# Final layernorm of a one-layer transformer: two portions and one expert's rows go from ScalarE to VectorE

## The edit

Portions 6 and 7 are normalised by VectorE with a `tensor_scalar` (multiply by the reciprocal root, add the shift) in place of ScalarE's activation. Portion 5 gets a root group of its own. The roots and scales move to other places between the blocks of the last expert's up product. The last expert's rows are also normalised by VectorE. The small constant `eps` is set inside VectorE's linked chain, and its own semaphore is gone.

```diff
-    GROUP_ENDS = (0, 2, 5, NCH)
+    GROUP_ENDS = (0, 2, 5, 6, NCH)
+    DVE_ROWS_FROM = 6
...
         for n in range(NCH):
-            sp.wait_ge(ln_done, (n + 1) * TPC)
+            if n < DVE_ROWS_FROM:
+                sp.wait_ge(ln_done, (n + 1) * TPC)
+            else:
+                sp.wait_ge(ln_by_dve, (n - DVE_ROWS_FROM + 1) * TPC)
             sp.dma_start(out_by_partition[:, tiles_of(n), :], sums[:, tiles_of(n), :]).then_inc(stored, 16)
...
 # ScalarE, in relu(e) of the last expert, after its relu of block j
+                elif j == 0:
+                    root(2)
+                    normalise(3)
+                elif j == 2:
+                    normalise(4)
                 elif j == 4:
-                    root(2)
-                else:
-                    normalise((3, 4, None, 5)[j // 2])
+                    root(3)
+                    normalise(5)
-        act.wait_ge(w_step, 1)
+        act.wait_ge(w_step, 2)
...
-        normalise(6)
-        normalise(7)
         late_root(LATE, 0, ST)
         for s in range(ST):
             late_normalise(LATE, s)
         for s in range(ST):
             late_root(EX - 1, s, s + 1)
-            late_normalise(EX - 1, s)
 
     def vector(dve):
-        dve.memset(eps[:, :], EPS).then_inc(eps_done, 1)
...
+        link(dve.memset(eps[:, :], EPS))
...
+        def normalise(n):
+            dve.wait_ge(shift_done, group_of(n) + 1)
+            for at in range(n * TPC, (n + 1) * TPC):
+                dve.tensor_scalar(sums[:, at, :], sums[:, at, :], rstd[:, at:at + 1], shift[:, at:at + 1], ALU.mult,
+                                  ALU.add).then_inc(ln_by_dve, 1)
+
+        def late_normalise(e, s):
+            at = e - LATE
+            dve.wait_ge(late_sh, at * ST + s + 1)
+            dve.wait_ge(late_ready, at * ST)
+            dve.tensor_scalar(late_out[at][:, s, :], ye[e % 2][:, s, :], late_rstd[:, at, s:s + 1],
+                              late_shift[:, at, s:s + 1], ALU.mult, ALU.add).then_inc(late_ready, 1)
...
                 late_scales(EX - 1, s, s + 1)
+                late_normalise(EX - 1, s)
...
 # VectorE, in relu(e), after its relu of block j
                 if e == EX - 1 and j < 4:
+                    if j == 1:
+                        scales(2)
                     statistics(6 + j // 2)
                 elif e == EX - 1 and j == 5:
-                    scales(2)
+                    scales(3)
+                    normalise(6)
+                    normalise(7)
```

More of the change, by code:

```diff
@@ L1627, in expert_programs @@
     sums_in = t["x_in"]
-    eps_done = sem("last_eps_done")
     st_done = sem("last_stats_done")
@@ L1633, in expert_programs @@
     shift_done = sem("last_shift_done")
-    ln_done = sem("last_ln_done")
+    ln_done = sem("last_ln_done_by_act")
+    ln_by_dve = sem("last_ln_done_by_dve")
     stored = sem("stored")
@@ L1801, in scalar @@
                     keep_rows(n)
-                act.wait_ge(eps_done, 1)
                 act.activation(warm[:, :], eps[:, :], ACT.Sqrt)
```

## What the kernel has to compute

```python
def _layernorm(x, axis=-1, eps=1e-05):
    m = jnp.mean(x, axis=axis, keepdims=True)
    v = jnp.var(x, axis=axis, keepdims=True)
    return (x - m) / jnp.sqrt(v + eps)

# _L0_ffn_ref, after the routing: inputs (cap 512, 7 experts, 256)
h = jax.nn.relu(jnp.einsum('ceh,ehi->cei', inputs, experts_inter))
out = jnp.einsum('cei,eih->ceh', h, experts_out) * in_w[..., None]
combined = jnp.zeros_like(x_flat).at[used_idx].add(out.reshape(-1, hidden))
combined = combined + x_flat * (noop_w * noop_mask)[:, None]

x = _layernorm(x + _L0_attn_ref(x, ...), axis=-1)
x = _layernorm(x + _L0_ffn_ref(x, ...), axis=-1)
```

## Where the time went without the edit

| what | before |
|---|---|
| time, median of 3 (lowest, highest) | 1085.12 us (1083.78, 1085.55) |
| span of the profiled execution | 1081.5 us |
| TensorE busy | 1028.6 us (95%) |
| VectorE busy | 433.7 us (40%) |
| ScalarE busy | 822.0 us (76%) |
| GpSimd busy | 304.2 us (28%) |

### Its profile

One profiled execution on the slowest core, in us unless ns is written; L12 is line 12 of the kernel. 1 busy time (PEld: TensorE's weight loads), 2 busy tenths in 40 slices (PEclk: granted clock), 3 DMA queues, 4 the chain that ended last, 5 costly groups with the idle time before them and its releaser, 6 DMA issues. The chain is left out here.

```text
span 1081.5 us, 38394 instructions
## 1 busy us (share of the span) xinstructions
PE 1028.6 (95%) x16944; PEld 677.8 (63%) x16944; DVE 433.7 (40%) x1016; ACT 822.0 (76%) x833; POOL 304.2 (28%) x454
## 2 busy tenths in 40 slices
PE   9999899999999999999999999999997399999995
PEld 6555666566576574875665756857586246666664
DVE  5778243453252332225434623323257611111173
ACT  3664899999999999999999999999976164221154
POOL 3333022122112121112221521211340245555432
PEclk9999999999999999999999999999999589999998
DMA  6665312221211121112231121220209246444572
GB/s 198 212 202 169 99 50 83 61 64 56 71 53 54 50 56 40 52 40 75 88 117 58 48 78 51 56 55 25 85 12 297 50 128 175 118 118 116 130 281 101
DMA packets 76554, 104.74 MB, mean 97 GB/s; under 512 B 13774, under 2 KB 62556, under 8 KB 76380
## 3 DMA queue, kind: packets, MB, share of 16 engines
q1 hardware_dynamic: 65852, 87.94, 26.2%
q0 software_dynamic: 6080, 9.06, 4.0%
q10 hardware_dynamic: 4448, 5.19, 1.6%
HBM read 66.49 MB, written 31.48 MB: 91 GB/s over the span
## 5 line engine op out<-in xcount | busy, mean ns | idle before, releaser
L999 ACT ACTIVATE prob<-ps 128x1536 f32<-128x1536 f32 (+4 forms) x504 | 664.6, 1469 | 24.2 <-PE ps L955 22.8
L955 PE MATMUL ps<-q_stack,k_stack 99*32 99x128 bf16 (+18 forms) x8390 | 448.4, 303 | 10.6 <-ACT prob L999 8.7
L979 PE MATMUL ps<-prob,v_head 128*32 128x128 f32 (+7 forms) x7228 | 446.2, 339 | 0.7 <-DVE prob L1010 0.7
L955 PEld LDWEIGHTS ps<-q_stack,k_stack 123*32 123x32 bf16 (+3 forms) x8390 | 238.9, 96 | 176.5 <-ACT prob L999 106.8
L979 PEld LDWEIGHTS ps<-prob,v_head 128*32 128x32 f32 x7228 | 252.3, 109 | 66.2 <-issue 4.7
L1010 POOL TENSOR_TENSOR prob<-prob,near_bias 128x128 f32<-128x128 f32 x256 | 125.4, 493 | 529.9 <-ACT prob L999 529.6
L1010 DVE TENSOR_TENSOR prob<-prob,near_bias 128x128 f32<-128x128 f32 x256 | 83.5, 333 | 430.0 <-ACT prob L999 429.9
L1028 DVE RECIPROCAL o_rec<-o_den 128x128 f32<-128x128 f32 x128 | 112.9, 921 | 0.6
L1700 PE MATMUL ps<-xeT,w 128*128 128x512 f32 x224 | 100.1, 605 | 0.8 <-ACT xeT L1731 0.7
L1777 ACT ACTIVATE hT<-ps 128x512 f32<-128x512 f32 x28 | 16.7, 596 | 109.4 <-PE ps L1700 109.3
L1714 PE MATMUL ps<-w,hT 128*128 128x256 f32 x448 | 97.9, 379 | 0.0
(11 more groups left out here) (171 smaller groups left out, 601.8 us busy)
## 6 DMA issues: line engine op xcount, KB each, us to landing
qk_parts<-split SPq DMA_DIRECT2D x32, 384.0 KB, 3.0
w<-L_ffn_experts_inter_dram SPq DMA_DIRECT2D x7, 1024.0 KB, 6.0
w<-n_L_ffn_experts_out_dram SPq DMA_DIRECT2D x7, 1024.0 KB, 9.5
q_stack<-qk_parts SPq DMA_DIRECT2D x31, 192.0 KB
k_stack<-qk_parts SPq DMA_DIRECT2D x31, 192.0 KB
z_rows<-v SPq DMA_DIRECT2D x8, 516.0 KB, 9.2
heads<-o_out SPq DMA_DIRECT2D x128, 32.0 KB, 2.4
v<-in_L_attn_x_dram SPq DMA_DIRECT2D x8, 512.0 KB, 6.1
```

The costliest lines, as they stand in the source:

```text
L955: mm = pe.matmul(ps[k:k + keys, SLOT_BANKS * (c % 2) + bank, col:col + z - a], k_st[n % STACKS][0:rows, kb * P + k:kb * P + k + keys], q_s ...
L979: mm = pe.matmul(ps[32 * g:32 * g + 32, 6 + n % 2, column:column + width * times], vh[n % 2][:, kb, :], moving, start=g not in begun, stop ...
L999: act.activation(prob[:, c % RING, 0:at + z - a], ps[:, bank:bank + SLOT_BANKS, :].rearrange("p c n -> p (c n)")[:, 0:at + z - a], ACT.Exp ...
```

## A guess before measuring

The prediction took a chain of stores, not TensorE, to bound the kernel's end: last store 4.4 us sooner, GpSimd near 1061.6 us, then 15.5 us to 1077.1, 4.4 us gained. Forecast 1080.7 us, range 1079.3 to 1083.0.

## On the chip

The kernel needs nearly the same time, 0.38% less.

| | before | changed |
|---|---|---|
| time, median of 4 runs beside each other | 1085.34 us (1083.78 to 1085.67) | 1080.53 us (1080.13 to 1084.32) |
| ratio, with 95% interval | 1 | 0.9962 (0.9947 to 0.9978) |
| a second comparison on another occasion, 18 and 7 runs | 1086.01 us | 1082.79 us, ratio 0.9966 (0.9951 to 0.9980) |
| span of the profiled execution | 1081.5 us | 1082.5 us |
| from the start of the last up product to the end of the span | 38.97 us | 35.75 us |

What follows compares the result with a forecast made beforehand.

Steps and rivals of the forecast that it cites:

- I had summed 4.4 us: End of the kernel: GpSimd starts near 1061.6 us, the 15.5 us chain ends near 1077.1 us, 4.4 us gained.
- VectorE has room for eight normalisations: VectorE, free 1054.06 to 1056.80 us: eight tensor_scalars of 0.3 to 0.4 us end near 1057.2; TensorE needs its relu later.
- the last store is issued 4.4 us earlier: Last portion's store: issued at 1061.58 us before; VectorE's normalisations ending near 1057.2 us bring it 4.4 us sooner.
- GpSimd then starts 4.4 us earlier: GpSimd's first scatter, at 1066.00 us before, follows the earlier last store and starts near 1061.6 us.
- The stores land sooner after the last issue, not later: Landing of the last three stores: following each other closely, they may cost some tenths of a microsecond.
- expert 5's first row block, which I had taken to be ready in time: Expert 5's rows on ScalarE: they follow earlier too, since ScalarE is free for them from 1055.7 us.
- 15.5 us with no slack: GpSimd's start to the span's end: eight scatters and two landings, 1066.00 to 1081.5 us before, length carried over unchanged.
- 4.9 us before it would set the end: Expert 6's last row block: ready at 1073.13 us against GpSimd's last scatter at 1078.01, margin 4.9 us.
- the last expert's rows on VectorE are worth little: Expert 6's last row block: VectorE's own normalisation saves it some 0.3 us, so it stays just behind the chain.

## Review

### Why the prediction was right, and where its sum was off

I had predicted 1080.7 us, between 1079.3 and 1083.0; the measured medians are 1080.53 us and, on another occasion, 1082.79 us. The direction and the mechanism are right: an earlier last store lets the stores of the corrected rows start earlier. The agreement of the first median to 0.2 us is partly chance: what the change does to the end of the kernel is 3.2 us in the traces, and I had summed 4.4 us. The ratios, 0.9962 and 0.9966, stand for about 4 us, and 3.2 us lies within their intervals.

Places below are in microseconds from the start of the last expert's up product. A scatter is GpSimd's indirect store of one block of 128 rows; its landing is the time from its issue until its data are in DRAM.

The main cause is that the last portion is stored 4.5 us earlier. The kernel ends in a chain: all eight portions stored, then four scatters of expert 5's rows, their landing, four scatters of expert 6's rows, their landing. Before, ScalarE normalised portions 5, 6 and 7 in one piece behind its last relu, so the last store was issued at 19.05 us, and the first scatter came at 23.47 us. In the changed kernel the last store is issued at 14.55 us, the first scatter comes at 19.36 us, and the end at 35.75 us in place of 38.97 us. With the new root groups and portions 6 and 7 on VectorE, but the last expert's rows on ScalarE, the ratio was 0.9961 (0.9948 to 0.9974), all of the gain. The new root groups alone, which let ScalarE normalise portion 5 ahead of its last relu, also gave all of it: 0.9964 (0.9952 to 0.9977), last store at 17.08 us. The move of portions 6 and 7 without the new root groups was not tried.

Point by point:

- The step that VectorE has room for eight normalisations was right. They took 2.67 us in a row (estimated 0.3 to 0.4 us each), and the products of TensorE kept their 14.07 and 13.98 us.
- The step that the last store is issued 4.4 us earlier was right (4.50 us). That GpSimd then starts 4.4 us earlier was nearly right, 4.11 us, but two errors cancel in it. The stores land sooner after the last issue, not later (SyncE's wait for them is 2.4 us in place of 3.2): before, a 16 KB packet of instructions fell into the last store, and in the changed kernel it does not. The first scatter is then held back 1.17 us by expert 5's first row block, which I had taken to be ready in time. With that block's statistics taken earlier the first scatter moved on from 19.36 to 18.19 us.
- The step "15.5 us with no slack" from the first scatter to the end is the term that was mis-sized. It measures 16.4 us in the changed kernel. The part that grew is from the fourth scatter to the fifth: 5.1 us against 4.2 us before. There GpSimd waits for expert 5's rows to land, and a 16 KB packet of instructions, 25.0 us after the start of the last up product, occupies one of the 16 DMA engines for 1.5 us (the packet's time is 6.2% of the 16 in a stretch of 1.5 us); the last three of the scatter's 48 packets begin as it ends. With 32 instructions added at the end of TensorE's work the packet was gone from that stretch, and the step fell to 3.27 us. The 4.2 us of before were no undisturbed value either: a packet from 28.69 to 29.75 us held up the same landing there. The chain had slack as well: with the first scatter held back by 0.98 us the end stayed (35.65 us).
- I had given the last row block 4.9 us before it would set the end, from its being ready to the start of the last scatter. Where the last scatter did wait for it, it followed 1.5 us behind (row block 30.41 us, scatter 31.88 us). So the last scatter could come only 3.6 us earlier than the 35.48 us of before, and not 4.4 us. With the instruction packet out of the way it came at 31.89 us and the end at 35.12 us.
- That the last expert's rows on VectorE are worth little was right: alone they gave a ratio of 0.9997 (0.9986 to 1.0008).
- What I missed is that VectorE wasn't needed. With the new root groups and all rows on ScalarE the kernel took 1082.21 us. The first scatter is 1.5 us later there, and the same instruction packet swallows the difference: it holds up packets of the third scatter, and the fifth starts at 28.48 us against 28.53 us.

The Trainium skill, "Runtime: NRT & Kernel Launch", section "Instruction fetch mechanics", says that each engine's instruction memory is refilled in blocks of 16 KiB by DMA, and that such fetches are mostly hidden. The size agrees with the larger instruction packets of this trace. Hidden it is for TensorE, whose last down product took 13.98 us with the packet at 25.0 us and without it; but it delays another engine's transfer, by 0.9 us before and 1.8 us in the changed kernel, measured against the 3.27 us without it. "DMA: Bandwidth & Descriptors" in the Trainium skill, section "Why a DMA increments its semaphore by 16 and not by 1", says that only the full count of 16 means that all data has landed; that agrees with the fifth scatter, which started 1.2 to 1.3 us after the last packet of expert 5's scatters, late or not, in every profile.

The final landing, from the issue of the last scatter to the end, was 2.91 to 3.96 us over all 13 profiles. The span always ended 0.8 to 1.1 us after the last packet of the last scatter, and what differs is how late that packet is: 2.1 to 3.0 us after the issue. In the four longest (2.49, 2.66, 2.97 and 3.02 us) packets left over begin as an instruction packet of 8 KB ends. No run moved these small packets alone.

Three things stay open. What sets the places of the instruction packets was not found. That each delayed packet shared its DMA engine with the instruction packet is inferred from their times and numbers. And once the last scatter waits for its row block (normalised by VectorE), it starts about 1.5 us after that block is ready, while the first one followed its row block (by ScalarE) by about 1 us; why was not tried.

### What to carry to other kernels

Where a kernel ends in waits for landed transfers, find the event that releases each link before pricing a shorter one. Here 4.5 us won at the last store became 3.2 us at the end, since the next releaser (a row block that depended on no store) and an instruction fetch at a fixed place stood behind it. A wait measured once can hold such a collision already: three of the waits of before that the sum carried over did (the stores', expert 5's scatters' and the final one). First try to give the last piece of work an earlier place on the engine that has it; moving it to another engine may add nothing. And when executions differ by 4 us from upstream causes, compare the stretch behind a fixed event of the profile, which agreed within 0.1 us in the two profiles of the changed kernel.

### What the hardware showed that I had not expected

- An engine's instruction packet (16 KB, 0.9 to 1.6 us in the last 20 us of the traces) delayed the landing of another engine's scatter: fourth to fifth scatter 5.11 us with it, 3.27 us without it. In six profiles the scatter's last three packets began within 0.02 us of the end of the instruction packet.
- The place of that packet did not move with 32 instructions added far ahead of the last up product (25.04 us after its start), and moved when 32 were added at the end of TensorE's work.
- The same program varied by almost 5 us between executions (1080.13 to 1084.92 us). The two that were profiled differ by 3.75 us at the start of the last up product (1046.75 against 1043.00 us): 1.2 us arise before 50 us at a granted clock of 1.00 in both, 0.5 us between 100 and 150 us (clock 0.97 against 1.00), and 1.9 us between 850 and 900 us (0.79 against 0.82 from 840 to 930 us).
